# Flamingo cross-attention block on one core: last product scaled from PSUM, 8-bit rounding of activations, other banks for the first gate/up tiles, alternating inner order

## The chip, the core and the metric

The kernel runs on one core of a Trainium2 chip. The metric is the time of one execution on the device in microseconds (us), from repeated runs. Engines: TensorE (PE), its weight load (PEld), VectorE (DVE), ScalarE (ACT), GpSimd (POOL), SyncE (SP). They run side by side and wait for each other on semaphores.

## What is computed

A cross-attention block with a gated residual, then a fake-quantised gated feed-forward block with a gated residual. x is 2048 x 256, the context 1601 x 192, 16 heads of 16, inner width 704.

```python
x = x + tanh(g_xattn[0]) * xattn(layernorm(x), ctx_768, Wq, bq, Wk, bk, Wv, bv, Wo, bo)
x = x + tanh(g_ffn[0]) * ffn(layernorm(x), clip_x, clip_down, w_gate, w_up, w_down)

def _act_fake_quant(x, clip_factor):            # one scale for the whole tensor
    scale = sigmoid(clip_factor) * max(abs(x)) / 127
    return clip(round(x / scale), -128, 127) * scale
def ffn(x, ...):
    xq = _act_fake_quant(x, clip_x[0])
    gate = xq @ quant(w_gate).T ; up = xq @ quant(w_up).T
    h = _act_fake_quant(silu(gate) * up, clip_down[0])
    return h @ quant(w_down).T
```

Each scale needs the maximum of the whole tensor, so the feed-forward part has two barriers: nothing of x may be rounded before the maximum over x is known, and nothing of h before the maximum over h is known.

## The kernel before, in words

**Attention** (up to about 616 us). For 4 blocks of 512 tokens and 4 groups of 4 heads, PE forms scores, ACT exponentiates them, PE multiplies with the values into PSUM bank 3 (`SCR`). For each of the 16 outputs but the last, ACT copies bank 3 to `U` (L712), and POOL multiplies by the inverse sums (L610). The last output is done by DVE in the open: it transposes `U` (L1311), inverts the sums (L1313), transposes back (L1316) and multiplies into `OdT` (L1319), which releases `u_free`; PE then finishes the last four token tiles of the output product (L956 ahead of that release, L1023 behind it).

**Second normalisation and the scale of x.** DVE forms x, its statistics and its maximum (L1223 to L1350), then signals `sc_ready`. Meanwhile PE runs `keep_warm(WARM_X, 0)`, 44 dummy products of 128x128 f32 (L846), in its own queue ahead of everything that follows.

**Rounding x.** xn2(n), n = 0..3, are four quarters of 4 token tiles. Rounding adds and subtracts the constant MAGIC in f32: DVE rounds n = 0 and 2 (L1355), ACT n = 1 and 3 (L760); then DVE subtracts and clips from above into bf16 (L1363) and clips from below (L1364), signalling `f_xq`. PE transposes each quarter into bank 4 + n (L1033), ACT copies quarters 0 and 1 out (L754), DVE quarters 2 and 3 (L1376).

**Gate/up.** 24 tiles k (4 blocks n of 512 tokens, 6 inner tiles i; i = 5 has only 64 rows). PE writes tile k into banks 2(k % 4) and 2(k % 4) + 1 (L1056) once tile k - 4 was read. ACT applies silu (L771); for 15 of the tiles ("pooled") ACT also scales the up part (L773) and POOL multiplies (L626), for the others DVE does both in one instruction (L1386). DVE takes the maximum of every tile (L1393). PE transposes of quarters 1 to 3 are interleaved with tiles 0 to 2: the banks 5 to 7 that they use belong to tiles 2 and 3.

**The scale of h.** DVE reduces (L1395), PE spreads the maximum over the partitions (L1061) between two runs of dummy products (`WARM_H` = 22 and `WARM_D` = 24, L846), DVE forms the scale and signals `sch_ready` (L1402).

**Rounding h, down product.** Block n = 0: DVE rounds inner tiles 0 and 1 (L1407), ACT 2 to 5 (L777), then DVE clips all of it in two passes (L1415, L1416). Blocks 1 to 3: ACT rounds tiles 0 to 2 and 5 (L777), POOL tiles 3 and 4 (L632); ACT clips tiles 0 to 3 and 5 from below (L781) and DVE from above (L1428); DVE clips tile 4 in both passes (L1415, L1416). For each of 16 token tiles t PE then sums 6 products (L1070) into bank t % 6; it waits for the block's `hq_ready` and, from t = 6, for the bank. DVE multiplies by the scales (L1434); for t < 12 POOL adds x (L635), for the last four DVE does (L1437). SP stores each tile (L521). DVE's order is: block 0, block 1, multiply t = 0..3, block 2, multiply 4..7, block 3, multiply 8..11, 12..15.

## Time and profile before

| | |
|---|---|
| runs | 691.65, 692.84, 693.63 us, median 692.84 |
| the profiled execution | 692.01 us, of it the span of the core 689.8 us |
| busy, share of the span | PE 96%, DVE 86%, ACT 76%, POOL 17% |
| mean granted clock of PE | 0.968 of full |
| the chain that ended last | PE 75%, DVE 11%, ACT 7%, issue 4%, DMA 2% |

Times in the rows are microseconds from the start of the span. A row of a timeline gives start, duration, engine, line, operation, output<-input with shapes, and the count of merged instructions; in brackets the idle time of the engine before it and what ended that. About 616 us of the span is attention, which the change touches only at its very end; the last 74 us are a chain of short stages, each of which can be followed instruction by instruction.

### The profile page before, as it was taken

Reading aid. Unit: us, or ns where it says so; the run is one execution under the profiler, and the core shown is the slowest. Engines: PE = TensorE matmul, PEld = TensorE weight load, DVE = VectorE, ACT = ScalarE, POOL = GpSimd, SP = SyncE. Lnnn points to the kernel's source line nnn. Section 1 sums busy time; section 2 is a strip of 40 time slices with the busy share of each in tenths; the row PEclk is TensorE's granted clock in tenths of the full one; section 3 lists DMA queues with packets and bytes.
Section 4 is the critical chain, followed back from the end, with each engine's and each line's share of the span. In section 5 each row is a group of like instructions: output and inputs, shape, how many; then the busy total and the mean of one; then the engine's idle time right before and its main releaser. Section 6 shows DMA issues by size and latency. Waiting matters only on the chain.

```text
span 689.8 us, 13969 instructions
## 1 busy us (share of the span) xinstructions
PE 662.9 (96%) x5609; PEld 323.5 (47%) x5612; DVE 595.7 (86%) x751; ACT 524.4 (76%) x982; POOL 114.1 (17%) x117
## 2 busy tenths in 40 slices
PE   8899699899999999999999999999999999998987
PEld 6454344344444444444444444444444444447474
DVE  6778459999999999999999999999999995688887
ACT  3246458788788888888888888888878887764965
POOL 4614800400000000000000000000000004200845
PEclk9959769999999999999999999999999999999998
DMA  8675600200001010101000100010000001000003
GB/s 210 181 206 188 218 1 3 65 15 26 17 28 29 9 29 17 35 10 36 10 27 11 35 11 27 11 34 12 26 19 2 12 9 54 8 3 1 0 1 123
DMA packets 26994, 30.32 MB, mean 44 GB/s; under 512 B 12001, under 2 KB 18658, under 8 KB 26930
## 3 DMA queue, kind: packets, MB, share of 16 engines
q1 hardware_dynamic: 25330, 26.55, 13.3%
q0 software_dynamic: 560, 2.16, 1.0%
q8 instruction: 44, 0.72, 0.4%
q10 hardware_dynamic: 1040, 0.72, 0.4%
q14 instruction: 20, 0.16, 0.1%
HBM read 17.32 MB, written 7.93 MB: 37 GB/s over the span
## 4 chain that ended last, share of the span: by engine, by line
PE 75%; DVE 11%; ACT 7%; issue 4%; DMA 2%; POOL 0%; ACTq 0%; DVEq 0%; POOLq 0%
PE PS L902 27%; PE PS L891 20%; PE PS L875 16%; DVE mx L1153 5%; ACT probs L721 3%; PE PS L835 2%; PE PS L967 2%; PE PS L802 1%; PE PS L1070 1%; ACT V L771 1%; PE PS L818 1%; PE PS L803 1%; DVE nparts L1170 1%; ACT U L712 1%; DMA q_scr<-probs 1%
## 5 line engine op out<-in xcount | busy, mean ns | idle before, releaser
L721 ACT ACTIVATE probs<-PS 128x512 f32<-128x512 f32 (+1 forms) x832 | 435.8, 601 | 92.0 <-PE PS L891 79.6
L1153 DVE TENSOR_REDUCE mx<-PS 128x2 f32<-128x1024 f32 x384 | 449.7, 1220 | 44.1 <-PE PS L875 34.1
L891 PE MATMUL PS<-QS,KS 64*128 64x512 f32 (+1 forms) x832 | 236.2, 439 | 4.1 <-ACT probs L721 3.3
L902 PE MATMUL PS<-probs,V 128*32 128x384 f32 (+5 forms) x3056 | 236.0, 408 | 0.0
L875 PE MATMUL PS<-KS,QS 64*128 64x512 f32 (+1 forms) x1024 | 189.8, 402 | 5.7 <-DVE mx L1153 4.4
L891 PEld LDWEIGHTS PS<-QS,KS 64*128 64x128 f32 (+1 forms) x832 | 100.7, 183 | 94.0 <-ACT probs L721 75.0
L875 PEld LDWEIGHTS PS<-KS,QS 64*128 64x128 f32 x1024 | 91.1, 189 | 107.3 <-issue 61.6
L902 PEld LDWEIGHTS PS<-probs,V 128*32 128x32 f32 (+1 forms) x3056 | 69.8, 109 | 93.7 <-issue 75.8
L610 POOL TENSOR_TENSOR big<-U,R 128x512 f32<-128x512 f32 x15 | 19.3, 1284 | 422.8 <-DMA R<-r_scr 422.8
L1156 DVE TENSOR_REDUCE mx<-PS 128x8 f32<-128x528 f32 x32 | 21.7, 682 | 13.5 <-PE PS L875 13.5
L846 PE MATMUL PS<-ident 128*128 128x128 f32 x214 | 27.3, 292 | 1.8 <-POOL ident L533 1.8
L846 PEld LDWEIGHTS PS<-ident 128*128 128x128 f32 x214 | 26.8, 207 | 2.6 <-POOL ident L533 1.8
L1056 PE MATMUL PS<-probs,QSf 128*128 128x512 bf16 (+1 forms) x93 | 21.8, 380 | 2.3 <-ACT probs L754 1.3
L626 POOL TENSOR_TENSOR KSf<-V 128x512 f32<-128x512 f32 x15 | 18.8, 1275 | 11.9 <-ACT V L773 11.9
L544 POOL TENSOR_TENSOR probs<-probs 128x512 f32<-128x512 f32 (+2 forms) x11 | 13.0, 1183 | 38.6 <-ACT probs L705 38.5
L1223 DVE SCALAR_TENSOR_TENSOR x_sb<-PS,scal,x_sb 128x512 f32<-128x512 f32 x8 | 5.9, 750 | 14.9 <-PE PS L967 13.3
L1070 PE MATMUL PS<-QSf,big 128*128 128x256 bf16 x96 | 15.4, 295 | 1.9 <-DVE big L1416 1.9
L802 PE MATMUL PS<-big 96*128 96x256 f32 (+1 forms) x26 | 11.9, 549 | 5.4 <-ACT V L658 5.4
L575 POOL TENSOR_SCALAR xn<-xn,winv 128x256 f32<-128x256 f32 (+1 forms) x14 | 7.2, 535 | 58.3 <-DVE winv L1143 58.3
L835 PE MATMUL PS<-big,probs 128*128 128x512 f32 x32 | 15.6, 610 | 1.0 <-ACT big L681 1.0
L771 ACT ACTIVATE V<-PS,winv 128x512 f32<-128x512 f32 (+1 forms) x24 | 16.2, 722 | 0.5 <-PE PS L1056 0.5
L1056 PEld LDWEIGHTS PS<-probs,QSf 128*128 128x128 bf16 (+1 forms) x96 | 8.7, 100 | 14.3 <-issue 3.1
(155 smaller groups left out, 381.9 us busy)
## 6 DMA issues: line engine op xcount, KB each, us to landing
QS<-q_scr SPq DMA_DIRECT2D x42, 128.0 KB
q_scr<-probs SPq DMA_DIRECT2D x7, 512.0 KB, 4.6
KS<-k_scr SPq DMA_DIRECT2D x6, 400.2 KB, 4.4
out<-xn SPq DMA_DIRECT2D x16, 128.0 KB, 1.7
R<-r_scr SPq DMA_DIRECT2D x60, 32.0 KB, 1.8
x_sb<-in_x SPq DMA_DIRECT2D x3, 512.0 KB, 6.5
KS<-probs SPq DMA_DIRECT2D x12, 100.1 KB, 3.0
KS<-probs SPq DMA_DIRECT2D x12, 100.0 KB, 2.4
```

The source lines that it names most:

```text
L610: pool.tensor_tensor(dst, U[:, n % 2, :], R[:, :], ALU.mult).then_inc(u_free, 1)
L721: act.activation(probs[0:r, (i // GH) % PRING, j, :], PS[0:r, score_bank(i), :], ACT.Exp, scale=SCALE).then_inc(exp_done, 1)
L771: act.activation(silu[0:r, k % 4, :], PS[0:r, 2 * (k % 4), :], ACT.Silu, scale=winv[0:r, 0, i:i + 1]).then_inc(silu_ready, 1)
L835: mm = pe.matmul(dst[:, :], wq_sb[:, a, P * m:P * m + P], xnT[:, a, QB * c:QB * c + QB], start=(a == 0), stop=(a == 1))
L846: pe.matmul(PS[:, bank, 0:P], ident[:, :], ident[:, :], start=True, stop=True)
L875: mm = pe.matmul(PS[:, bank + e, k * w:k * w + w], QR[r0:r0 + HALF, g, p, P * t:P * t + P], KR[r0:r0 + HALF, PAIRS * g + p, n0:n0 + w], st ...
L891: pe.matmul(PS[0:r, score_bank(i), :], KR[r0:r0 + HALF, PAIRS * g + p, P * kt:P * kt + r], QR[r0:r0 + HALF, g, p, :], start=True, stop=Tru ...
L902: mm = pe.matmul(PS[32 * j:32 * j + 32, SCR, P * q0:P * q1], V[0:r, kt, GH * g + j, :], probs[0:r, (KT * n + kt) % PRING, j, P * q0:P * q1 ...
L1056: mm = pe.matmul(PS[0:r, 2 * (k % 4) + w, :], wT[:, w, a, P * i:P * i + r], xqT[:, a, QB * n:QB * n + QB], start=(a == 0), stop=(a == 1))
L1070: mm = pe.matmul(PS[:, t % 6, 0:D], hq[0:r, i, P * t:P * t + P], wdT[0:r, i, :], start=(i == 0), stop=(i == IT - 1))
L1153: dve.tensor_reduce(top[:, p, :, t], PS[:, bank:bank + 2, :], AX.X, ALU.max).then_inc(mx_reduced, 1)
L1156: dve.tensor_reduce(top[:, p, :, :], src, AX.X, ALU.max).then_inc(mx_reduced, 1)
```

## The change

Four edits.
1. The last attention output is transposed and multiplied by DVE straight from PSUM bank 3; ACT's copy to `U` for it is gone (L741, L1310 to L1319).
2. x and h are rounded by writing to 8-bit integers (`xi`, `hi`) and then copied to bf16 (`widen_x`, `widen_h`): the passes with MAGIC and both clips are gone. Block 0 of h: DVE rounds inner tiles 0 and 1, ACT 2, 3 and 5, POOL 4. Blocks 1 to 3: ACT rounds 0 to 2 and 5, POOL 3 and 4, and DVE widens all of it, in one instruction over five inner tiles and one for the last.
3. Tiles 0 to 3 of gate/up use banks 0 to 3, each pair twice; from tile 4 on the pair is (k - 2) % 4. So one transposed quarter of x is made ahead of each of the tiles 1, 2 and 3, and DVE copies quarters 1 to 3 out, ACT only quarter 0. Tile 4 waits for all three copies of DVE.
4. For odd t the down product runs through the inner tiles from 5 to 0.

```diff
@@ -24,6 +24,7 @@
...
 I32 = mybir.dt.int32
+I8 = mybir.dt.int8
 F32R = mybir.dt.float32r
@@ -186,8 +187,6 @@
...
         eps_sb = sb("eps_sb", [P, 1])
-        magic = sb("magic", [P, 1])
-        unmagic = sb("unmagic", [P, 1])
         scal = sb("scal", [P, 24])
@@ -212,6 +211,9 @@
...
         xqT = probs[:].rearrange("p a b n -> p (a b n)").bitcast(BF16)[:, TOK * D:2 * TOK * D].rearrange("p (a n) -> p a n", a=HALVES)
+        hi = probs[:].rearrange("p a b n -> p (a b n)")[:, 4096:4096 + IT * NQ // 4].bitcast(I8).rearrange("p (i n) -> p i n", i=IT)
+        xi = probs[:].rearrange("p a b n -> p (a b n)")[:, 4096 + IT * NQ // 4:4096 + IT * NQ // 4 + TOK * D // 4].bitcast(I8).rearrange(
+            "p (t d) -> p t d", t=TOK)
         qs = QSf[:, :]
@@ -320,12 +322,24 @@
...
-        LENT, LOWERED = 3, 4
+        LENT = 3
         OWN = 2
...
+        def gu_pair(k):
+            return k % 2 if k < 4 else (k - 2) % 4
+        def gu_bank(k):
+            return 2 * gu_pair(k)
+        def gu_before(k):
+            return max([q for q in range(k) if gu_pair(q) == gu_pair(k)], default=None)
@@ -582,9 +596,7 @@
...
                     const(10, pool.tensor_copy(identb[:, :], ident[:, :]))
-                    pool.memset(R[:, :], 1.0)
-                    pool.memset(magic[:, :], MAGIC)
-                    const(11, pool.memset(unmagic[:, :], QMAX + 1 - MAGIC))
+                    const(11, pool.memset(R[:, :], 1.0))
                     pool.wait_ge(evac, at[("t", 1, 1)] + 1)
@@ -627,9 +639,10 @@
...
             pool.wait_ge(sch_ready, 1)
-            for n in range(1, NB):
-                h = hid[:, LENT:IT - 1, QB * n:QB * n + QB]
-                pool.tensor_scalar(h, h, col(INVH), MAGIC, ALU.mult, ALU.add).then_inc(hp_ready, 1)
+            for n in range(NB):
+                i0 = LENT + 1 if n == 0 else LENT
+                pool.tensor_scalar(hi[:, i0:IT - 1, QB * n:QB * n + QB], hid[:, i0:IT - 1, QB * n:QB * n + QB], col(INVH), 0.0,
+                                   ALU.mult, ALU.add).then_inc(hp_ready, 1)
             for t in range(TOK - 4):
@@ -738,7 +751,6 @@
...
                 exp_tile(i)
-            output_out(NB - 1, NG - 1)
@@ -757,9 +769,8 @@
...
                     act.wait_ge(xn2_ready, 2)
-                act.activation(xn2(n), xn2(n), ACT.Identity, scale=col(INVX), bias=magic[:, 0:1]).then_inc(f_u, 1)
-            for n in range(2):
-                turned_x(n)
+                act.activation(xi[:, 4 * n:4 * n + 4, :], xn2(n), ACT.Identity, scale=col(INVX)).then_inc(f_u, 1)
+            turned_x(0)
             act.wait_ge(scales_ready, 1)
@@ -768,30 +779,17 @@
...
                     tile_formed(act, k - 4)
-                act.activation(silu[0:r, k % 4, :], PS[0:r, 2 * (k % 4), :], ACT.Silu, scale=winv[0:r, 0, i:i + 1]).then_inc(silu_ready, 1)
+                act.activation(silu[0:r, k % 4, :], PS[0:r, gu_bank(k), :], ACT.Silu, scale=winv[0:r, 0, i:i + 1]).then_inc(silu_ready, 1)
                 if k in POOLED:
-                    act.activation(upb[0:r, k % 4, :], PS[0:r, 2 * (k % 4) + 1, :], ACT.Identity, scale=winv[0:r, 1, i:i + 1]).then_inc(up_ready, 1)
+                    act.activation(upb[0:r, k % 4, :], PS[0:r, gu_bank(k) + 1, :], ACT.Identity, scale=winv[0:r, 1, i:i + 1]).then_inc(up_ready, 1)
             act.wait_ge(sch_ready, 1)
             def round_h(n, r, i0, i1):
-                h = hid[0:r, i0:i1, QB * n:QB * n + QB]
-                act.activation(h, h, ACT.Identity, scale=scal[0:r, INVH:INVH + 1], bias=magic[0:r, 0:1]).then_inc(hu_ready, 1)
-            def lower_clip_h(n, r, i0, i1):
-                act.activation(hq[0:r, i0:i1, QB * n:QB * n + QB], hid[0:r, i0:i1, QB * n:QB * n + QB], ACT.Relu,
-                               bias=unmagic[0:r, 0:1]).then_inc(hl_ready, 1)
+                act.activation(hi[0:r, i0:i1, QB * n:QB * n + QB], hid[0:r, i0:i1, QB * n:QB * n + QB], ACT.Identity,
+                               scale=scal[0:r, INVH:INVH + 1]).then_inc(hu_ready, 1)
...
-                i0, i1 = (OWN, IT - 1) if n == 0 else (0, LENT)
-                round_h(n, P, i0, i1)
+                round_h(n, P, *((OWN, LENT + 1) if n == 0 else (0, LENT)))
                 round_h(n, ILAST, IT - 1, IT)
-                if n:
-                    act.wait_ge(hu_ready, 2 * n + 2)
-                    lower_clip_h(n, P, 0, LENT)
-                    act.wait_ge(hp_ready, n)
-                    lower_clip_h(n, P, LENT, LOWERED)
-                    lower_clip_h(n, ILAST, IT - 1, IT)
@@ -1040,34 +1038,32 @@
...
                 r = irows(i)
-                if k == 1:
-                    turn_x(1)
-                    turn_x(2)
-                if k == 2:
-                    turn_x(3)
-                if k in (0, 2):
-                    pe.wait_ge(turned_act, 1 if k == 0 else 2)
-                if k == 2:
-                    pe.wait_ge(turned_dve, 2)
-                if k >= 4:
-                    tile_read(pe, k - 4)
+                if 1 <= k <= 3:
+                    turn_x(k)
+                if k == 0:
+                    pe.wait_ge(turned_act, 1)
+                if k == 4:
+                    pe.wait_ge(turned_dve, 3)
+                if gu_before(k) is not None:
+                    tile_read(pe, gu_before(k))
                 for w in range(2):
                     for a in range(HALVES):
-                        mm = pe.matmul(PS[0:r, 2 * (k % 4) + w, :], wT[:, w, a, P * i:P * i + r], xqT[:, a, QB * n:QB * n + QB], start=(a == 0), stop=(a == 1))
+                        mm = pe.matmul(PS[0:r, gu_bank(k) + w, :], wT[:, w, a, P * i:P * i + r], xqT[:, a, QB * n:QB * n + QB], start=(a == 0), stop=(a == 1))
                 mm.then_inc(gu_mm, 1)
             tile_read(pe, NB * IT - 4)
-            keep_warm(WARM_H, 0)
+            keep_warm(WARM_H, gu_bank(NB * IT - 4))
             pe.wait_ge(spread_ready, 1)
...
             for t in range(TOK):
-                pe.wait_ge(hq_ready, 4 * (t // 4) + 2)
+                pe.wait_ge(hq_ready, 4 + 2 * (t // 4))
                 if t >= 6:
                     pe.wait_ge(y_tmp, t - 5)
-                for i in range(IT):
+                for k in range(IT):
+                    i = k if t % 2 == 0 else IT - 1 - k
                     r = irows(i)
-                    mm = pe.matmul(PS[:, t % 6, 0:D], hq[0:r, i, P * t:P * t + P], wdT[0:r, i, :], start=(i == 0), stop=(i == IT - 1))
+                    mm = pe.matmul(PS[:, t % 6, 0:D], hq[0:r, i, P * t:P * t + P], wdT[0:r, i, :], start=(k == 0), stop=(k == IT - 1))
                 mm.then_inc(d_mm, 1)
@@ -1307,8 +1303,8 @@
...
             n = NB * NG - 1
-            dve.wait_ge(u_ready, n + 2)
-            dve.transpose(UT[:, :], U[:, n % 2, :]).then_inc(u_ch, 1)
+            dve.wait_ge(probs_free, KT * n + KT + PRING)
+            dve.transpose(UT[:, :], PS[:, SCR, :]).then_inc(u_ch, 1)
             dve.wait_ge(u_ch, 1)
@@ -1316,7 +1312,7 @@
...
             dve.wait_ge(odd_free, 2 * NB)
-            dve.tensor_tensor(OdT[:, 1, :], U[:, 1, :], R[:, :], ALU.mult).then_inc(u_free, 1)
+            dve.tensor_tensor(OdT[:, 1, :], PS[:, SCR, :], R[:, :], ALU.mult).then_inc(u_free, 1)
@@ -1351,27 +1347,23 @@
...
             def round_x(n):
-                chained[0] += 1
-                dve.tensor_scalar(xn2(n), xn2(n), col(INVX), MAGIC, ALU.mult, ALU.add).then_inc(stat_ch, 1)
-            def clip_x(n):
+                link(dve.tensor_scalar(xi[:, 4 * n:4 * n + 4, :], xn2(n), col(INVX), None, ALU.mult))
+            def widen_x(n):
...
                     dve.wait_ge(f_u, n // 2 + 1)
-                else:
-                    dve.wait_ge(stat_ch, chained[0])
-                link(dve.tensor_scalar(xq[:, 4 * n:4 * n + 4, :], xn2(n), -MAGIC, QMAX, ALU.add, ALU.min))
-                dve.tensor_scalar(xq[:, 4 * n:4 * n + 4, :], xq[:, 4 * n:4 * n + 4, :], -QMAX - 1, None, ALU.max).then_inc(f_xq, 1)
+                dve.tensor_copy(xq[:, 4 * n:4 * n + 4, :], xi[:, 4 * n:4 * n + 4, :]).then_inc(f_xq, 1)
             round_x(0)
-            clip_x(0)
+            widen_x(0)
             dve.tensor_scalar(winv[:, 0:2, :], wsc[:, 0:2, :], col(SX), None, ALU.mult).then_inc(scales_ready, 1)
-            clip_x(1)
+            widen_x(1)
             round_x(2)
-            clip_x(2)
-            clip_x(3)
-            for n in range(2, 4):
+            widen_x(2)
+            widen_x(3)
+            for n in range(1, 4):
                 dve.wait_ge(tr_mm, n + 1)
@@ -1383,7 +1375,7 @@
...
                     dve.wait_ge(silu_ready, k + 1)
-                    dve.scalar_tensor_tensor(hid[0:r, i, QB * n:QB * n + QB], PS[0:r, 2 * (k % 4) + 1, :], winv[0:r, 1, i:i + 1],
+                    dve.scalar_tensor_tensor(hid[0:r, i, QB * n:QB * n + QB], PS[0:r, gu_bank(k) + 1, :], winv[0:r, 1, i:i + 1],
                                              silu[0:r, k % 4, :], ALU.mult, ALU.mult).then_inc(h_ready, 1)
@@ -1401,31 +1393,17 @@
...
-            def round_h(n, i0, i1):
-                chained[0] += 1
-                h = hid[:, i0:i1, QB * n:QB * n + QB]
-                dve.tensor_scalar(h, h, col(INVH), MAGIC, ALU.mult, ALU.add).then_inc(stat_ch, 1)
-                dve.wait_ge(stat_ch, chained[0])
-            def clip_h(n):
-                q = lambda r, i0, i1: hq[0:r, i0:i1, QB * n:QB * n + QB]
-                def both(r, i0, i1):
-                    link(dve.tensor_scalar(q(r, i0, i1), hid[0:r, i0:i1, QB * n:QB * n + QB], -MAGIC, QMAX, ALU.add, ALU.min))
-                    dve.tensor_scalar(q(r, i0, i1), q(r, i0, i1), -QMAX - 1, None, ALU.max).then_inc(hq_ready, 1)
-                if n == 0:
-                    dve.wait_ge(hu_ready, 1)
-                    both(P, 0, IT - 1)
-                    dve.wait_ge(hu_ready, 2)
-                    both(ILAST, IT - 1, IT)
-                else:
-                    dve.wait_ge(hp_ready, n)
-                    both(P, LOWERED, IT - 1)
-                    for k, (r, i0, i1) in enumerate(((P, 0, LENT), (P, LENT, LOWERED), (ILAST, IT - 1, IT))):
-                        dve.wait_ge(hl_ready, 3 * n - 2 + k)
-                        dve.tensor_scalar(q(r, i0, i1), q(r, i0, i1), 2 * QMAX + 1, -QMAX - 1, ALU.min, ALU.add).then_inc(hq_ready, 1)
+            def widen_h(n, r, i0, i1):
+                dve.tensor_copy(hq[0:r, i0:i1, QB * n:QB * n + QB], hi[0:r, i0:i1, QB * n:QB * n + QB]).then_inc(hq_ready, 1)
+            def widen_rows(n):
+                dve.wait_ge(hp_ready, n + 1)
+                dve.wait_ge(hu_ready, 2 * n + 1)
+                widen_h(n, P, 0, IT - 1)
+                dve.wait_ge(hu_ready, 2 * n + 2)
+                widen_h(n, ILAST, IT - 1, IT)
@@ -1436,15 +1414,21 @@
...
-            round_h(0, 0, OWN)
-            clip_h(0)
+            link(dve.tensor_scalar(hi[:, 0:OWN, 0:QB], hid[:, 0:OWN, 0:QB], col(INVH), None, ALU.mult))
+            widen_h(0, P, 0, OWN)
+            dve.wait_ge(hu_ready, 1)
+            widen_h(0, P, OWN, LENT + 1)
+            dve.wait_ge(hp_ready, 1)
+            widen_h(0, P, LENT + 1, IT - 1)
+            dve.wait_ge(hu_ready, 2)
+            widen_h(0, ILAST, IT - 1, IT)
             link(dve.tensor_scalar(wrow, wrow, col(SH), None, ALU.mult))
-            clip_h(1)
+            widen_rows(1)
             for n in range(NB):
...
                 if n + 2 < NB:
-                    clip_h(n + 2)
+                    widen_rows(n + 2)
```

## Rows read from the trace of the kernel before

**Rows 1.** The chain that ended last, in order of time: start, us, what ran.
```profile
616.08 3.65 PE PS L956 x16
619.73 0.88 PE PS L1023 x4
...
656.58 0.75 DVE KSf L1386
...
686.41 0.42 DVE xn L1437
```

**Rows 2.** Timeline, end of attention, ACT and DVE (columns as told above).
```profile
615.46 1.37 DVE L1217 TENSOR_SCALAR big<-x_sb,mv,rstd 128x256 f32<-128x256 f32 x4
616.15 0.60 ACT L712 ACTIVATE U<-PS 128x512 f32<-128x512 f32 x1 [3.15 <-PE PS L902]
...
618.56 0.69 DVE L1319 TENSOR_TENSOR big<-U,R 128x512 f32<-128x512 f32 x1
```

**Rows 3.** Timeline of PE from 621 us to the end.
```profile
621.30 9.99 PE L846 MATMUL PS<-ident 128*128 128x128 f32 x88
631.47 0.61 PE L1033 MATMUL PS<-identb,probs 128*128 128x128 bf16 x8 [0.19 <-DVE probs L1364]
633.42 0.81 PE L1056 MATMUL PS<-probs,QSf 128*128 128x512 bf16 x3 [1.34 <-ACT probs L754]
...
663.11 5.52 PE L846 MATMUL PS<-ident 128*128 128x128 f32 x48
670.54 15.38 PE L1070 MATMUL PS<-QSf,big 128*128 128x256 bf16 x96 [1.90 <-DVE big L1416]
```

**Rows 4.** Groups by line and shape, DVE, 600 to 664 us: count, busy us, mean ns.
```profile
L1363 DVE TENSOR_SCALAR probs<-big 128x1024 bf16<-128x1024 f32 x3 | 2.1, 691 | 0.1
L1364 DVE TENSOR_SCALAR probs<-probs 128x1024 bf16<-128x1024 bf16 x4 | 1.7, 427 | 0.1
...
L1376 DVE COPY probs<-PS 128x1024 bf16<-128x1024 bf16 x2 | 1.4, 688 | 0.4 <-PE PS L1033 0.4
```

**Rows 5.** Timeline of ACT, 630 to 640 us.
```profile
630.48 1.23 ACT L760 ACTIVATE xn<-xn,magic,scal 128x1024 f32<-128x1024 f32 x1
...
635.64 0.68 ACT L771 ACTIVATE V<-PS,winv 128x512 f32<-128x512 f32 x1
...
639.24 0.69 ACT L771 ACTIVATE V<-PS,winv 128x512 f32<-128x512 f32 x1 [0.18 <-PE PS L1056]
```

**Rows 6.** Timeline of DVE, 664 to 682 us, some of its instructions one by one.
```profile
664.20 0.75 DVE L1407 TENSOR_SCALAR KSf<-KSf,scal 128x1024 f32<-128x1024 f32 x1
665.92 2.66 DVE L1415 TENSOR_SCALAR big<-KSf 128x2560 bf16<-128x2560 f32 x1 [0.96 <-ACT KSf L777]
668.61 1.23 DVE L1416 TENSOR_SCALAR big<-big 128x2560 bf16<-128x2560 bf16 x1
...
671.45 0.68 DVE L1428 TENSOR_SCALAR big<-big 128x1536 bf16<-128x1536 bf16 x1
...
676.11 0.70 DVE L1416 TENSOR_SCALAR big<-big 128x512 bf16<-128x512 bf16 x1
...
682.09 1.73 DVE L1434 TENSOR_TENSOR xn<-PS,QSf 128x256 f32<-128x256 f32 x5
```

**Rows 7.** Timeline of POOL in the same stretch, some of its instructions one by one.
```profile
664.22 1.64 POOL L632 TENSOR_SCALAR KSf<-KSf,scal 128x1024 f32<-128x1024 f32 x1 [5.17 <-DVEq L1402]
...
666.95 2.08 POOL L632 TENSOR_SCALAR KSf<-KSf,scal 128x1024 f32<-128x1024 f32 x1
...
675.82 0.84 POOL L635 TENSOR_TENSOR xn<-xn,x_sb 128x256 f32<-128x256 f32 x1 [0.78 <-DVE xn L1434]
678.21 0.72 POOL L635 TENSOR_TENSOR xn<-xn,x_sb 128x256 f32<-128x256 f32 x1 [1.55 <-DVE xn L1434]
```

**Rows 8.** Groups by line and shape, POOL, 560 to 690 us: count, busy us, mean ns.
```profile
L579 POOL TENSOR_SCALAR xn<-xn 128x1536 bf16<-128x1536 f32 x1 | 1.5, 1481 | 0.1
L577 POOL TENSOR_SCALAR xn<-xn 128x1536 f32<-128x1536 f32 x1 | 1.5, 1472 | 0.1
```

## The prediction

> **What bounds the kernel now.** I read the chain of waits first. All edits lie in the last 74 us, and there the chain is a string of short stages on changing engines [rows 1]; the busy shares of the whole span say nothing about them. For each stage I then looked at the timeline of the engine that the chain names, and at that of the engine next in line, to see what is late next if the first gets faster. Four things are to be seen.
> (a) At the end of attention the chain is on PE, not on the last attention output: PE runs L956 and then L1023 from 619.73 [rows 1].
> (b) From 621.30 PE works off 88 passes of dummy products and is through at 631.29, 0.19 before the first rounded quarter of x arrives [rows 3]. It does the same behind the maximum of h: 663.11 + 5.52 = 668.63, then idle for 1.90 until the clipped block 0 arrives [rows 3]. The dummies are in PE's own queue, so no speed of the rounding moves these two ends relative to what went before them.
> (c) In gate/up ACT is without a gap from tile 3 on: silu of tile 3 starts at 639.24, released by PE [rows 5]. DVE's last stretch from tile 20 on follows ACT's pace [rows 1].
> (d) In the down product DVE ends at 686.83 [rows 1] and PE at 670.54 + 15.38 = 685.92 [rows 3]: both are nearly full, so both must be followed.
>
> **Edit 1, last output from PSUM: 0.** ACT's copy ends at 616.75, but DVE is held by L1217 until 615.46 + 1.37 = 616.83 anyway [rows 2], so DVE can't start its transpose earlier than before. It ends its last multiply at 618.56 + 0.69 = 619.25 [rows 2], and PE is busy with L956 until 619.73 [rows 1]. That cover of 0.48 us also hides two reads from PSUM in place of SBUF, should they be slower: 512 columns that cost 0.69 would have to cost 0.24 more each. What ACT issues behind the removed copy is a table load that nobody waits for.
>
> **Edits 2 and 3 up to the maximum of h: -1.2.** Two instructions of 1024 columns stand for three. Rounding f32 to 8 bits has its nearest row in f32 to bf16, 0.69; widening 8 bits to bf16 has two neighbours, 0.69 with an f32 source and 0.43 with a bf16 source [rows 4]. I take 0.69 for both, since one side is not 16-bit in either; the bound above is one column per DVE cycle, about 1.2, as L1319, which goes at that pace, took 0.69 for 512 columns [rows 2]. So the first quarter is there at 629.38 + 2 x 0.69 + 0.05 = 630.8, in place of 631.34. PE is busy with dummies until 631.29, so of 0.5 us only 0.17 counts: L1033 starts at 631.30, not 631.47 [rows 3]. ACT has its own two roundings behind it by then (630.48 + 1.23 = 631.71 [rows 5], before the transposes end at 631.9). With its 0.61 and the 1.34 of ACT's copy behind it [rows 3] tile 0 starts at 633.25 and is done some 0.8 later, at 634.05. ACT used to copy quarter 1 next, 1.0 us and the wait for it, and began silu at 635.64 [rows 5]; now it begins at 634.06. From here PE sets the pace: four products of a tile take 0.86 and eight transposes 0.46 (20.09 us for 86 products, less waits, and 0.61 with its latency [rows 3]). Tile 1 is done at 634.05 + 1.32 = 635.4, tile 2 at 636.7, tile 3 at 638.0. Before, ACT got tile 3 at 639.24 [rows 5]. Tile 4 waits for DVE's third copy: the transposes end at 637.12, the copy takes 0.69 [rows 4], 637.8, just in time. The banks used twice cost nothing: tile 2 needs tile 0 read, which ACT has done at 635.2, before PE gets there at 635.8. ACT is then gapless from 638.0, 1.2 us earlier. DVE enters its loop at 638.0 where before it started tile 2 at 639.2, so it isn't behind ACT, and it has some 0.3 us of idle per three tiles to catch up. All up to `sch_ready` moves by -1.2. With 1.2 us for each 8-bit instruction, tile 3 comes at 638.4: -0.8. If the widening takes 0.43, nothing more is won, since the dummies bound it: -1.2.
>
> **Edit 2, block 0 of h: about -0.1.** Times here are on the old scale; the 1.2 goes off at the end. DVE has five instructions now: round 2 tiles, widen 2, 2, 1 and 1. Alone that would be 0.69 + 0.67 + 0.67 + 0.41 + 0.41 = 2.85, done at 667.1. But PE's dummies end at 668.63 [rows 3], so at most 1.9 us can be had. And DVE isn't alone. POOL rounds at the same time, four instructions where there were three. The rows show these two engines taking turns: L1416 with 512 columns, some 0.29 when POOL is idle (0.43 for 1024 [rows 4], less 0.13), took 0.70 at 676.11, that is until POOL's addition ended at 675.82 + 0.84 = 676.66, and 0.15 more [rows 6, 7]. L1416 over 2560 columns at 668.61 ended 0.81 behind POOL's last rounding (666.95 + 2.08 = 669.03) [rows 6, 7]. POOL in turn needed 0.91 after DVE let go at 664.95, and 0.45 in the other case, 669.03 against 668.58 [rows 6, 7]. An engine that waits gets its turn ahead of the other's next instruction. So the new sequence is: DVE rounds until 664.89; POOL's 512 columns until 665.4; DVE widens, 0.67, 666.1; POOL 0.92, 667.0; DVE 0.67, 667.7; POOL 0.92, 668.6; DVE 0.41, 669.0; POOL 0.92, 669.9; DVE 0.41, 670.35. Before, the block was ready at 670.49. With POOL's shorter turn of 0.45 the end is 668.65. I take 0.92, the turn whose beginning can be seen in the row.
> The Trainium skill, "SBUF — State Buffer", section "SBUF: two separate sides", says that VectorE in a two-port mode and GpSimd hold a shared port for a whole instruction, and the other blocks. By that rule the gain of this stage is the small one; the two waits above agree.
>
> **Edits 2 and 4, down product: +0.15.** S is the end of block 0. DVE has to do: L1442 0.34; three times the widening of five tiles and of the last; 16 multiplies; four additions. L1428 over three rows of 512 took 0.68 where one pass at four columns per cycle is 0.54 with its start: an odd number of rows isn't split evenly [rows 6]. Five rows at two columns per cycle then take as long as six: 1.6 + 0.14 = 1.74. L1415 over five rows fits, 2.66 with 0.93 of waiting for POOL [rows 6]. The last tile costs 0.40. Multiplies cost 0.35 each when they queue (five in 1.73 [rows 6]), a multiply with its addition 0.85. Together 0.34 + 3 x 2.14 + 12 x 0.35 + 4 x 0.85 = 14.4. Blocks 2 and 3 meet POOL's additions, 0.72 each [rows 7]; two instructions of each block wait 0.4 to 0.6, 2.1 in all. End at S + 16.5. Before it was 686.83 - 670.49 = 16.35: less work on DVE, since ACT clipped from below, but 1.9 us of waiting for PE. PE isn't late now: at 15.38 / 16 = 0.96 per token tile [rows 3] tile 3 is done at S + 3.9, when DVE has just queued for it (0.34 + 2.14 + 3 x 0.35 = 3.5), and later ones wait for DVE: block 2 is there at S + 7.0, block 3 at S + 11.7, tile 15 at S + 15.6. So the alternating order (edit 4), whatever it saves PE, is covered, unless DVE gets quicker.
> The Trainium skill, "VectorE: DVE Perf Modes", section "What auto-detection actually checks", gives pairs of packed values only where every tensor is 16-bit, and two ports for any single source in SBUF. That speaks against the change: the clip of bf16 went at up to four columns per cycle, the widening from 8 bits at two. Rows agree for bf16 (0.43 for 1024 columns against 0.69); no row shows 8 bits.
>
> **Sum.** -1.2 - 0.1 + 0.15, about -1.2 us against the profiled execution of 692.01. That one lies 0.8 below the median of the runs, 692.84; set against the median the sum is 691.6, and I lean by 0.1 to the side of the shorter turns: 691.5.
>
> **Rivals.**
> *Turns don't bite.* If POOL's turn is 0.45, or DVE keeps the port between queued instructions, block 0 is ready at 668.65, PE goes on without a gap, and the waits among blocks 2 and 3 halve: -1.2 - 1.85 - 0.9 = -3.9, 688.9. For it speaks the 0.45 at 669.03, against it the five waits of DVE.
> *8 bits go at one column per cycle.* Then DVE needs no turn with POOL: block 0 at 668.9, and each later block 2.8 + 0.66. S + 0.34 + 3 x 3.46 + 4.2 + 3.4 = S + 18.3 = 687.2, less 0.8: -0.4, 692.4. No row of 8 bits excludes it.
> *POOL is slow at writing 8 bits* (the other side). The place is `hi` of inner tiles 3 and 4, on which all widening of block 0 waits in turn. f32 to bf16 costs POOL no more than f32 to f32, 1.48 against 1.47 for 1536 columns [rows 8], so this needs a cost of the integer form. Block 0 has 3.5 such turns; what the other stages bring is gone when each turn grows by 1.2 / 3.5 = 0.35, that is from 1.45 us per 1024 columns. At twice the cost, block 0 is ready at 673.7: +3.3 + 0.15 - 1.2 = +2.2, 695.0.
> *The integers don't shorten anything* would be the second rival again; that the change leaves ACT's copy on the path is excluded by [rows 2].
>
> **How the numbers follow.** Chances: forecast 0.48 (690.7 to 692.3), turns don't bite 0.28, one column per cycle 0.12, POOL slow 0.12. A measurement of this kernel can tell about 0.3%, 2.1 us, from no change. Of the forecast's own range a fifth lies beyond it (0.10), of the first rival nearly all (0.26): faster 0.36. Of the slow POOL about half, and a little for the scatter of runs: slower 0.07. Same: 0.57. The range leaves out the slow POOL and the far end of the first rival: 688.8 to 693.2.
>
> **What would show it.** DVE's L1363 successors at 0.69 and f_xq before the dummies end; silu of tile 0 behind tile 0 at once, of tile 3 about 1.2 us earlier; widening of 1024 columns in block 0 lasting 1.5 us with waits for POOL; PE's gap before L1070 about 1.7 us; widening of five tiles 1.74; and no wait of DVE for L1070. A gap of 0 there means the first rival, widening of 2.8 the second, POOL's turns of 1.5 and more the third. The prediction is wrong if a price of an 8-bit form is far from 0.69 on any of the three engines, or if the turns are taken otherwise.

## The result and the profile after

The changed kernel takes 688.12 us (median of 8 runs, 686.87 to 689.52), the kernel before 692.17 us (8 runs, 691.16 to 693.63). The ratio is 0.9938 (95% interval 0.9924 to 0.9951). It is 4.05 us or 0.6% faster, clear of the noise, where I had forecast 1.3 and given a range that ended at 688.8. The time is near that of the first rival, "turns don't bite" (688.9), to which I had given 0.28.

The profiled execution took 688.97 us, its span is 687.1. Where the time went is best counted from the end of attention, the start of the 88 passes of dummy products: 621.30 before [rows 3], 621.49 after. In these two traces and the eleven of my experiments it lies between 619.93 and 623.05 with attention untouched, so this point carries most of the scatter, and what comes behind it hardly any.

| us from the start of the dummies | before | after | change |
|---|---|---|---|
| DVE's first rounding of h starts | 42.90 | 41.56 | -1.34 |
| block 0 of h ready (DVE ends it) | 49.19 | 45.44 | -3.75 |
| TensorE starts the down product | 49.24 | 45.84 | -3.40 |
| DVE's last addition ends | 65.53 | 60.89 | -4.64 |
| POOL's last addition ends | 64.44 | 61.48 | -2.96 |
| end of the span | 68.50 | 65.61 | -2.89 |

So three stages gave 1.3, 2.4 and 0.9 us on DVE, and 1.75 came back behind DVE's last instruction. The other 1.1 us between 2.9 and 4.05 isn't in any stage that the change touches, except for two small memsets; more on it below. Without it the time would lie inside the range.

Of the chain of the kernel after, in order of time, these pieces matter:

```profile
621.65 9.82 PE PS L844 x88
631.47 0.46 PE PS L1031 x8
...
637.14 3.34 PE PS L1051 x14
...
663.84 2.53 DVE big L1398 x3
...
666.93 1.06 DVE QSf L1426
668.02 2.58 DVE big L1398 x2
...
671.32 8.19 POOL xn L648 x8
679.51 0.86 POOLq L145
680.37 2.59 POOL xn L648 x3
```

Against [rows 1], the last engine in the chain isn't DVE any more but POOL, with its additions of x. Timeline of TensorE of the kernel after, the rows that answer to [rows 3]:

```profile
621.49 9.99 PE L844 MATMUL PS<-ident 128*128 128x128 f32 x88
631.31 0.61 PE L1031 MATMUL PS<-identb,probs 128*128 128x128 bf16 x8
633.26 0.81 PE L1051 MATMUL PS<-probs,QSf 128*128 128x512 bf16 x3 [1.34 <-ACT probs L766]
...
661.97 5.52 PE L844 MATMUL PS<-ident 128*128 128x128 f32 x48
667.33 3.20 PE L1066 MATMUL PS<-QSf,big 128*128 128x256 bf16 x24
670.96 9.86 PE L1066 MATMUL PS<-QSf,big 128*128 128x256 bf16 x72 [0.43 <-DVE big L1398]
```

The gap of 1.90 ahead of the down product is gone: block 0 of h is ready at 666.93, before the dummies end. Timelines of DVE and POOL of the kernel after, some of their instructions one by one, answering to [rows 6] and [rows 7]:

```profile
663.05 0.75 DVE L1417 TENSOR_SCALAR probs<-KSf,scal 128x1024 int8<-128x1024 f32 x1
663.84 0.99 DVE L1398 CAST big<-probs 128x1024 bf16<-128x1024 int8 x1
664.75 0.68 DVE L1398 CAST big<-probs 128x1024 bf16<-128x1024 int8 x1
665.35 1.26 DVE L1398 CAST big<-probs 128x512 bf16<-128x512 int8 x1
666.53 0.40 DVE L1398 CAST big<-probs 64x512 bf16<-64x512 int8 x1
666.86 1.12 DVE L1426 TENSOR_SCALAR QSf<-QSf,scal 128x256 f32<-128x256 f32 x1
668.02 2.56 DVE L1398 CAST big<-probs 128x2560 bf16<-128x2560 int8 x1
...
672.15 1.74 DVE L1398 CAST big<-probs 128x2560 bf16<-128x2560 int8 x1
```

```profile
663.07 1.21 POOL L644 TENSOR_SCALAR probs<-KSf,scal 128x512 int8<-128x512 f32 x1 [5.17 <-DVEq L1394]
664.27 2.06 POOL L644 TENSOR_SCALAR probs<-KSf,scal 128x1024 int8<-128x1024 f32 x1
...
666.31 1.53 POOL L644 TENSOR_SCALAR probs<-KSf,scal 128x1024 int8<-128x1024 f32 x1
...
672.00 1.95 POOL L648 TENSOR_TENSOR xn<-xn,x_sb 128x256 f32<-128x256 f32 x1
...
675.46 1.81 POOL L648 TENSOR_TENSOR xn<-xn,x_sb 128x256 f32<-128x256 f32 x1
...
678.78 0.72 POOL L648 TENSOR_TENSOR xn<-xn,x_sb 128x256 f32<-128x256 f32 x1
```

To be seen here: the 8-bit forms have about the prices that I took (0.75 and 0.69 for 1024 columns, 1.74 for five rows of 512). The second widening of block 0, from 664.75 to 665.43, doesn't wait at all, though a rounding of POOL has been standing since 664.27 and ends only at 666.33, 2.06 long. The fourth, at 666.53, goes ahead of a POOL instruction that has been standing since 666.31. But POOL does get in ahead of the third (1.26 us for 512 columns) and of the scaling of the row (L1426, 1.12 us), and both of these stand in the queue like the two others: each starts by the trace before the one ahead of it has ended. And in blocks 2 and 3 it is POOL that waits: an addition of 0.72 takes 1.95 and 1.81 while DVE widens.

### The profile page after: what moved, and what is told of

The parts are those of the page before. It is cut to its first block, busy times and chain, and to the rows that moved or that the text cites. A ratio compares the mean times of both kernels' runs of the same rounds, so it can differ in the third digit from the quotient of the medians.

```text
span 687.1 us, 13944 instructions
## 1 busy us (share of the span) xinstructions
PE 660.5 (96%) x5609; PEld 323.0 (47%) x5612; DVE 594.0 (86%) x739; ACT 513.3 (75%) x971; POOL 117.7 (17%) x116
## 4 chain that ended last, share of the span: by engine, by line
PE 77%; DVE 9%; ACT 5%; issue 3%; POOL 2%; DMA 2%; ACTq 0%; POOLq 0%; DVEq 0%
PE PS L900 27%; PE PS L889 20%; PE PS L873 16%; DVE mx L1149 5%; ACT probs L734 3%; PE PS L1051 3%; PE PS L833 2%; PE PS L965 2%; POOL xn L648 2%; PE PS L844 2%; PE PS L800 1%; PE PS L816 1%; PE PS L801 1%; ACT U L725 1%; DMA probs<-in_WkT 1%
## 5 line engine op out<-in xcount | busy, mean ns | idle before, releaser
L671 ACT ACTIVATE V<-PS 128x256 f32<-128x256 f32 (+1 forms) x13 | 5.0, 383 | 13.4 <-PE PS L801 13.4
L1385 DVE TENSOR_REDUCE hmx<-KSf 128x1 f32<-128x512 f32 (+1 forms) x24 | 14.9, 672 | 0.0
```

## The experiments

All are compared with the same kernel before, in five rounds each; the ratios have an interval of 0.12 to 0.25% on each side. Differences of 1 us stand out better in the trace, counted from the start of the dummies to the end of the span ("tail": 68.50 before, 65.61 changed).

**Edit 1 undone.**
```diff
                 exp_tile(i)
+            output_out(NB - 1, NG - 1)
...
-            dve.wait_ge(probs_free, KT * n + KT + PRING)
-            dve.transpose(UT[:, :], PS[:, SCR, :]).then_inc(u_ch, 1)
+            dve.wait_ge(u_ready, n + 2)
+            dve.transpose(UT[:, :], U[:, n % 2, :]).then_inc(u_ch, 1)
...
-            dve.tensor_tensor(OdT[:, 1, :], PS[:, SCR, :], R[:, :], ALU.mult).then_inc(u_free, 1)
+            dve.tensor_tensor(OdT[:, 1, :], U[:, 1, :], R[:, :], ALU.mult).then_inc(u_free, 1)
```


> The changed kernel with edit 1 undone: ACT copies the last attention output to U and DVE works from there. My theory: nothing, within 0.3 us of the changed kernel, since DVE is held by the second normalisation until the copy is done and TensorE's own queue hides the rest. Rival: the copy was on the path; then 0.6 us more, L1021 starts later after the end of attention.

Measured: 688.87 us, ratio 0.9951 (0.9932 to 0.997); tail 65.53. DVE's transpose takes 0.71 from SBUF as from PSUM, and starts 0.77 us behind TensorE's first product for the output here, 0.74 in the changed kernel. The edit is worth nothing, as expected.

**Edit 3 undone.**
```diff
         def gu_pair(k):
-            return k % 2 if k < 4 else (k - 2) % 4
+            return k % 4
...
-                if 1 <= k <= 3:
-                    turn_x(k)
+                if k == 1:
+                    turn_x(1)
+                    turn_x(2)
+                if k == 2:
+                    turn_x(3)
-                if k == 0:
-                    pe.wait_ge(turned_act, 1)
-                if k == 4:
-                    pe.wait_ge(turned_dve, 3)
+                if k in (0, 2):
+                    pe.wait_ge(turned_act, 1 if k == 0 else 2)
+                if k == 2:
+                    pe.wait_ge(turned_dve, 2)
...
-            turned_x(0)
+            for n in range(2):
+                turned_x(n)
...
-            for n in range(1, 4):
+            for n in range(2, 4):
                 dve.wait_ge(tr_mm, n + 1)
```


> The changed kernel with edit 3 undone: tiles 0 to 3 use eight banks, quarters 1 and 2 of x are turned ahead of tile 1, ACT copies quarter 1 out. My theory: of the 1.2 us gained up to the maximum of h, 1.0 to 1.1 belongs to the banks and only 0.15 to the 8-bit rounding of x, so this kernel is 1.1 us slower than the changed one, and silu of tile 3 starts 1.1 us later. Rival: the gain is that of the shorter rounding; then within 0.3.

Measured: 689.36 us, ratio 0.9964 (0.9951 to 0.9976); tail 66.54. DVE's first rounding of h starts 42.54 us after the dummies, against 41.56 changed and 42.90 before. So the banks are worth 0.98 and the 8-bit rounding of x, with what goes with it, 0.36: the split is as expected, the small part a little larger.

**Edit 4 undone.**
```diff
-                    i = k if t % 2 == 0 else IT - 1 - k
+                    i = k
```


> The changed kernel with edit 4 undone: every token tile of the down product runs through the inner tiles forward. TensorE then stops 0.21 us ahead of the 64-row weights 16 times, not 8. My theory: TensorE's four token tiles take 3.46 us at full clock and DVE's cycle of widening and four multiplies 3.47, so nearly all is hidden: 0 to 0.6 us slower. Rival: TensorE sets the end; then 8 times 0.21, 1.7 us slower.

Measured: 688.11 us, ratio 0.9937 (0.9919 to 0.9955); tail 65.53. TensorE now runs almost without a gap, and DVE doesn't notice. Timeline of TensorE and DVE of this kernel:

```profile
666.69 14.07 PE L1066 MATMUL PS<-QSf,big 128*128 128x256 bf16 x96
```
```profile
670.18 1.40 DVE L1412 TENSOR_TENSOR xn<-PS,QSf 128x256 f32<-128x256 f32 x4
671.51 2.07 DVE L1398 CAST big<-probs 128x2560 bf16<-128x2560 int8 x2
```

With alternating order the 24 products of a block take 3.20, forward 14.07 / 4 = 3.5, which is what DVE needs for widening and four multiplies, 2.07 + 1.40. The edit saves TensorE time that it then waits. It was worth nothing here.

**DVE waits for the end of each widening.** This is the test of the step that failed.
```diff
+            widened = [0]
...
+                widened[0] += 1
                 dve.tensor_copy(hq[0:r, i0:i1, QB * n:QB * n + QB], hi[0:r, i0:i1, QB * n:QB * n + QB]).then_inc(hq_ready, 1)
+                dve.wait_ge(hq_ready, widened[0])
```


> The changed kernel, but DVE waits for the end of each widening of h before it takes the next instruction. It tests why block 0 was ready 2.3 us earlier after the scale than I forecast. Theory: DVE keeps the turn when its next instruction is already queued, and my sum let POOL in after each. Then POOL gets in between here: block 0 is ready 6 us after the scale in place of 4.0, TensorE has a gap of 1 to 2 us before the down product, 1 to 2 us slower in all. Rival: POOL's own pace or the prices of the 8-bit forms made the difference; then only the waits count, 8 times 0.04, 0.3 us.

Measured: 689.85 us, ratio 0.9963 (0.9948 to 0.9978); tail 66.96, 1.35 more than the changed kernel. Block 0 is ready 5.8 us after DVE's first rounding starts, not 3.9. Timelines of this kernel, the widenings of block 0, then TensorE, then POOL's additions of the first four tiles:

```profile
663.49 1.49 DVE L1401 CAST big<-probs 128x1024 bf16<-128x1024 int8 x1
...
665.02 1.22 DVE L1401 CAST big<-probs 128x512 bf16<-128x512 int8 x1
...
666.27 1.22 DVE L1401 CAST big<-probs 64x512 bf16<-64x512 int8 x1
```
```profile
667.55 6.25 PE L1066 MATMUL PS<-QSf,big 128*128 128x256 bf16 x48 [1.44 <-DVE big L1401]
```
```profile
670.67 3.76 POOL L648 TENSOR_TENSOR xn<-xn,x_sb 128x256 f32<-128x256 f32 x4 [3.45 <-DVE xn L1416]
```

This is the kernel that my sum described: every widening of block 0 waits for one instruction of POOL, and TensorE has a gap of 1.44 us. The only edit is a wait for DVE's own last instruction. Where POOL is idle, in block 1, that wait costs 0.11 us: the next instruction starts 0.03 behind the end of the last one and not 0.08 ahead of it. The three such waits within block 0 make 0.3 of the 1.9 us by which it is later; the rest is two more turns of POOL. So with the wait POOL gets in at every step. Without it, in the changed kernel, DVE went ahead of a standing POOL at two steps of four, and the same two in the traces of the five other kernels here in which POOL rounds all of its tiles by 8 bits (edit 1, 3 or 4 undone, stores from ACT's queue, memsets back). An instruction of DVE that is already standing is thus needed for going ahead, but it isn't enough: what lets POOL in at the two other steps stays open. The rival, that the prices or POOL's pace made the difference, falls.

**The kernel before with more dummy products.**
```diff
-WARM, WARM_MOVE, WARM_X, WARM_H, WARM_D = 14, 3, 44, 22, 24
+WARM, WARM_MOVE, WARM_X, WARM_H, WARM_D = 14, 3, 44, 22, 33
```


> The kernel before, with 33 dummy products in place of 24 behind the maximum of h, so that TensorE has no gap of 1.9 us before the down product. It prices the half clock that TensorE showed there for some 3 us. Theory: DVE waited 1.9 us for TensorE at half clock; with the clock kept this goes, 1.0 to 1.5 us faster than before. Rival: DVE was full anyway, as my sum had it; then within 0.4 us of before.

Measured: 691.55 us, ratio 1.0003 (0.9987 to 1.0019); tail 68.45. The gap is closed, TensorE starts at 672.27. Its granted clock, the number behind those of the five engines in the table of stretches, was 0.50 in the kernel before some 4 us after the start of the down product, that is 1.2 GHz, after an idle stretch of 1.9 us ahead of it; here, without that idle stretch, it is 1.00. The idle stretch alone doesn't decide it: the kernel with the rounding of h as before, told below, has the same gap of 1.90, down product from 668.85, and is granted 1.00 until 682. What lowered the clock is not shown. One stretch of each, the kernel before first, this one second, that one last (columns: us, busy time and count of PE, PEld, DVE, ACT, POOL, clock, DMA share, GB/s):

```profile
674.00:675.00 1.00, 1.00 (x6) 0.45 (x4) 0.23 (x1) 1.00 (x1) 1.00 (x2) 0.50 0.38 130
```
```profile
675.00:676.00 1.00, 1.00 (x9) 0.62 (x8) 0.56 (x2) 0.97 (x2) 1.00 (x2) 1.00 0.00 0
```
```profile
672.00:673.00 1.00, 1.00 (x10) 0.53 (x9) 0.86 (x3) 0.97 (x2) 1.00 (x2) 1.00 0.11 39
```

DVE's wait for TensorE shrinks from 1.9 to 0.44. And nothing is won, for another engine is late then. Timeline of DVE of this kernel:

```profile
682.36 0.91 DVE L1428 TENSOR_SCALAR big<-big 128x1536 bf16<-128x1536 bf16 x2 [1.19 <-ACT big L781]
683.58 0.28 DVE L1428 TENSOR_SCALAR big<-big 64x512 bf16<-64x512 bf16 x1 [0.32 <-ACT big L781]
```

Each of ACT's blocks is 2.36 of rounding and 2.80 of clipping, three of them without a gap: the clip of block 3 comes no earlier, 57.7 us from the dummies in both kernels. My theory (1.0 to 1.5 us) was wrong, the rival's number right, but not its reason: DVE wasn't full (it waited 1.19 and 0.32 us for ACT), ACT was a third limit at the same height. So the half clock of the down product isn't where the change got its time.

**ACT rounds all of h, POOL none.**
```diff
-            for n in range(NB):
-                i0 = LENT + 1 if n == 0 else LENT
-                pool.tensor_scalar(hi[:, i0:IT - 1, QB * n:QB * n + QB], ...).then_inc(hp_ready, 1)
...
-                round_h(n, P, *((OWN, LENT + 1) if n == 0 else (0, LENT)))
+                round_h(n, P, *((OWN, IT - 1) if n == 0 else (0, IT - 1)))
...
-                dve.wait_ge(hp_ready, n + 1)
...
-            dve.wait_ge(hp_ready, 1)
```


> The changed kernel, but ACT rounds the inner tiles 3 and 4 of h too, and POOL none. Theory: the waits of DVE behind block 0 (0.8 in the scaling of the row, 0.85 in the widening of block 1) are turns of POOL and go: 0.8 to 1.3 us faster than the changed kernel. Rival: ACT is then late with block 1; then the same or slower.

Measured: 686.06 us, ratio 0.9914 (0.9893 to 0.9935), 2.1 below the changed kernel; tail 63.95, 1.66 less, more than the 0.8 to 1.3 of my theory. Timeline of DVE of this kernel:

```profile
662.29 2.12 DVE L1394 CAST big<-probs 128x1024 bf16<-128x1024 int8 x4
664.34 0.34 DVE L1420 TENSOR_SCALAR QSf<-QSf,scal 128x256 f32<-128x256 f32 x1
666.06 2.08 DVE L1394 CAST big<-probs 128x2560 bf16<-128x2560 int8 x2 [1.38 <-ACT probs L783]
```

The four widenings take 2.12 without POOL (3.09 with it) and the scaling of the row 0.34 (1.12): these were POOL's turns. Part goes to the rival, ACT is 1.38 late with block 1, and the five-row widening of block 2 now waits 0.51 for an addition of POOL (2.25 in place of 1.74), so DVE's end moves by 0.7 only (60.17 from the dummies). The rest of the 1.66 is POOL: its additions start earlier and end at 59.89, not 61.48.

**The last four stores from ACT's queue.**
```diff
-            for t in range(TOK):
-                if t < TOK - 4:
-                    sp.wait_ge(y_ready, t + 1)
-                else:
-                    sp.wait_ge(y_last, t - TOK + 5)
+            for t in range(TOK - 4):
+                sp.wait_ge(y_ready, t + 1)
                 sp.dma_start(out[P * t:P * t + P, :], xn[:, t, :]).then_inc(stored, 16)
...
                 round_h(n, ILAST, IT - 1, IT)
+            for t in range(TOK - 4, TOK):
+                act.wait_ge(y_last, t - TOK + 5)
+                act.dma_start(out[P * t:P * t + P, :], xn[:, t, :]).then_inc(stored, 16)
```


> The changed kernel, but the last four token tiles are stored from ACT's queue, not behind the twelve others on SP's. In the changed kernel POOL's additions end at 682.97, after DVE's last at 682.38, and four stores still queue behind the one that waits for POOL: 4.7 us from DVE's last to the end, 3.0 before the change. Theory: this queue is the new end, 1.3 to 2.2 us faster. Rival: the time is that of the transfers themselves; then within 0.4.

Measured: 687.28 us, ratio 0.9938 (0.9915 to 0.9961); tail 63.61, 2.0 less than the changed kernel, though POOL's end is where it was (61.45, against 61.48). The median is 0.84 lower and the ratio to the kernel before of its session the same, so the runs by themselves don't show the gain; the trace of the stage does, and so does the kernel with both improvements, told below, beside the one in which ACT rounds all of h. Issues of the stores, changed kernel first, then this one:

```profile
672.07 13.21 SPq L535 DMA_DIRECT2D out<-xn  x16
```
```profile
679.99 2.94 ACTq L792 DMA_DIRECT2D out<-xn  x4
672.24 11.26 SPq L532 DMA_DIRECT2D out<-xn  x12
```

In the changed kernel SP issues until 685.28: the store of token tile 11 waits for POOL until 682.97, and the four tiles that DVE finished between 679.8 and 682.38 stand behind it and follow at intervals of 0.38 to 0.49, the last of them until 2.9 us after DVE was done. With two queues both are through by 683.5.

**The rounding of h as before.** All passes with MAGIC and the clips for h return (the lines of the kernel before, L1404 to L1428, L774 to L794, L630 to L632), the other edits stay.

> The changed kernel with the rounding of h as before (MAGIC and clips); x by 8 bits, the banks, PSUM and the alternating order stay. Theory: only the 1.2 to 1.3 us up to the maximum of h are left of the gain, plus at most 0.5 of the alternating order, so 1.2 to 1.8 us faster than before and 2.3 to 2.9 slower than the changed one. Rival: the alternating order carries part of the gain in the down product; then 2.5 us or more faster than before.

Measured: 690.00 us, ratio 0.9976 (0.9962 to 0.9989); tail 67.12, 1.38 less than before. The gain of 1.36 up to the maximum of h is all there (first rounding at 41.54), block 0 again takes 6.3 us with the gap of 1.90 in TensorE, and nothing else is won. So the 8-bit rounding of h carries the other 1.5 us of the tail, after what is given back at its end. From here to the changed kernel I had expected 2.3 to 2.9 us; it is 1.5 by the tail and 1.9 by the medians. I had taken it from the 4.05 of the medians, of which 1.1 lies in no stage.

**Both improvements together.** ACT rounds all of h and stores the last four tiles: the two diffs above in one kernel.

> The changed kernel with both: ACT rounds the inner tiles 3 and 4 of h, and stores the last four token tiles. Counted from the end of attention (the start of the first 44 dummy products), the changed kernel took 65.6 us, the first of these alone 63.95, the second alone 63.6. Theory: the two limits are different ones, DVE's work and the queue of stores, so they add: 62.3 to 62.9 us. Rival: both only took the same queue away; then 63.6, no better than one.

Measured: 684.25 us, ratio 0.9886 (0.9861 to 0.991), 7.6 us below the kernel before of the same session (691.84); tail 62.39. Of 1.66 + 2.00 = 3.66, 3.22 is there, within what was expected of two separate limits, and 1.8 us less in the median than ACT's rounding alone.

**POOL rounds two tiles of one block, fewer dummies.** As the last, with
```diff
...
+            pool.tensor_scalar(hi[:, LENT:IT - 1, QB:2 * QB], hid[:, LENT:IT - 1, QB:2 * QB], col(INVH), 0.0, ...)
...
-                round_h(n, P, *((OWN, IT - 1) if n == 0 else (0, IT - 1)))
+                round_h(n, P, *((OWN, IT - 1) if n == 0 else (0, LENT if n == 1 else IT - 1)))
...
+                if n == 1:
+                    dve.wait_ge(hp_ready, 1)
...
-WARM, WARM_MOVE, WARM_X, WARM_H, WARM_D = 14, 3, 44, 22, 24
+WARM, WARM_MOVE, WARM_X, WARM_H, WARM_D = 14, 3, 44, 22, 18
```


> As the one before, but POOL rounds inner tiles 3 and 4 of block 1 of h, so that DVE doesn't wait 1.4 us there for ACT, and 18 dummy products in place of 24 behind the maximum of h. Theory: DVE's work sets the end and gets 0.5 to 1.2 us less waiting, one turn of POOL in block 0 may take some back: 61.5 to 62.4 us from the end of attention. Rival: POOL's one turn costs as much as ACT's lateness did; then 62.3 to 62.9.

Measured: 684.36 us, ratio 0.9884 (0.9865 to 0.9904); tail 61.57. By the trace it is 0.82 better than the last, as expected: DVE's wait of 1.38 for ACT is gone, and one turn of POOL makes the four widenings 2.67 in place of 2.12. The run changes two things at once; the fewer dummies let TensorE start the down product 0.75 earlier, and what that alone is worth wasn't tested. By the medians the two can't be told apart, and both are clearly faster than the changed kernel.

**The unused memsets back.**
```diff
+        magic = sb("magic", [P, 1])
+        unmagic = sb("unmagic", [P, 1])
...
+                    pool.memset(magic[:, :], MAGIC)
+                    const(11, pool.memset(unmagic[:, :], QMAX + 1 - MAGIC))
```


> The changed kernel with the two small tensors of MAGIC and their memsets on POOL put back, unused. From the end of attention the change saves 2.9 us by the profiles, and the medians say 4.05. Theory: the other 1.1 us is scatter of the attention part, and this kernel takes the time of the changed one within 0.7 us, and the same 65.6 us from the end of attention. Rival: the memsets delay the start of attention; then 1 us slower than the changed kernel, with the same 65.6.

Measured: 689.35 us, ratio 0.9955 (0.9939 to 0.9972); tail 65.58. The tail is the same, the median is 1.2 above that of the changed kernel in its own session, and their intervals overlap. Taking the tail from the median leaves 623.8 here and 622.5 for the changed kernel; for the others that keep the memsets it leaves 623.4, 623.1 and 622.9, and for those without them 623.3, 622.8, 622.6, 622.9, 622.1, 623.7, 621.9 and 622.8. The means are 0.6 apart with a scatter of 0.5 on either side. So neither my theory nor its rival is settled: some tenths may come from the start of the kernel, the rest of the 1.1 us is scatter.

## Why the prediction was wrong

**What bounds the kernel**: right in all four readings, with (b) a little off: the first transpose came 10.17 after the start of the dummies before and 9.82 after, 0.35 and not 0.17 earlier, as the 9.99 of the dummies includes some 0.17 in which the next product can already start. The same holds for their second run, 661.97 + 5.52 = 667.49 with the down product at 667.33.

**Edit 1, 0**: right; undone, the tail stays at 65.53. DVE was held by the second normalisation as said.

**Edits 2 and 3 up to the maximum of h, -1.2**: right, -1.34. The terms held one by one: f32 to 8 bits 0.75 (taken 0.69), widening 0.69, tile 0 at 633.26 - 0.19 = 633.07 on the old scale (forecast 633.25), silu of tile 3 at 638.04 - 0.19 = 637.85 (forecast 638.0), with the wait of ACT on TensorE that marks it:

```profile
638.04 0.69 ACT L782 ACTIVATE V<-PS,winv 128x512 f32<-128x512 f32 x1 [0.62 <-PE PS L1051]
```

**Edit 2, block 0 of h, -0.1: this is the step that failed.** I let POOL in after each of DVE's instructions: "An engine that waits gets its turn ahead of the other's next instruction". From the first rounding to the end of block 0 that gave 670.35 - 664.20 = 6.15; it took 3.88. The sentence rested on rows of the kernel before in which POOL, in fact, did get its turn, but I didn't ask whether DVE had its next instruction standing there. In the changed kernel DVE's widenings come without a wait for each other, and DVE goes on ahead of a standing POOL twice in block 0 (664.75 and 666.53), though not ahead of the third widening. With a wait put between them it took 5.8, close to the forecast 6.15, and TensorE's gap was 1.44. The price of one turn, 0.92, was right (0.90 from 665.43 to 666.33); their number, four, was wrong: block 0 saw one whole turn and that of the 512 columns. The two turns too many are 1.8 of the 2.3 us.
The rule of the Trainium skill, "SBUF — State Buffer", section "SBUF: two separate sides", that the port is held for a whole instruction, agrees with the waits of block 0 (the widening at 663.84 ends 0.55 behind POOL's 664.28, the one at 665.35 ends 0.28 behind 666.33). Behind DVE's instructions over five rows of 512 it doesn't hold to their end: POOL's rounding ended 0.45 behind the clip that ended at 668.58 [rows 6, 7], where a turn takes 0.90 elsewhere, and the two long additions of 0.72 ended some 0.05 behind the widenings of blocks 2 and 3 (673.95 against 673.89, 677.27 against 677.22). So the 0.45 that I set aside belongs, it seems, to the five rows; no run tests that. What I had built on the rule, who is next, was mine, and no row showed it.

**Down product, +0.15**: measured -0.89 on DVE. The work was sized right: 2.07 for a block (forecast 2.14), 0.35 a multiply. The waits were not: forecast 2.1 in blocks 2 and 3, measured none there, but 0.78 in the scaling of the row (1.12 against 0.34) and 0.82 in block 1 (2.56 against 1.74), both for POOL's roundings, which had been kept waiting in block 0, and some 0.1 in each of the four last additions. It is the same kind of wrong step: in blocks 2 and 3 the waits fell to POOL. Why DVE's five-row widening got the port there at once, and not in block 2 of the kernel in which ACT rounds all of h, isn't shown.

**What was left out**: the end. I followed DVE and TensorE, and took POOL's additions and SP's stores as hidden. POOL, now the one who waits, ends 0.6 behind DVE, and SP's stores are in order. From DVE's last to the end of the span it is 4.72 us, before it was 2.97. The forecast had no term for that, +1.75 (with the last four stores on another queue 2.0 us go), and it partly cancels the two misses: -2.4 and -0.9 in place of -0.1 and +0.15, then +1.75. Together the stages gave -2.89, where I had forecast -1.2.

**Edit 4, 0**: right by the experiment: 65.53 against 65.61. TensorE has time to spare either way.

**The rivals.** "Turns don't bite" comes nearest, but its time, 688.9, is met in part by luck: it is -3.9, and the stages gave -2.89, the other 1.1 us being outside them. Of its two conditions POOL's turn of 0.45 isn't what happened in block 0 (0.90), and DVE's keeping the port happened at two steps of four. Its block 0 at 668.65 is 4.45 after the first rounding, measured 3.88; its waits of half size, 1.05 in blocks 2 and 3, measured none there and 1.6 ahead of them. One column per cycle is excluded by 0.69 for 1024 columns. POOL slow at 8 bits is excluded too: 512 columns end 0.48 behind DVE's rounding, 1024 columns 0.90 behind DVE's widening. The rule of the Trainium skill, "VectorE: DVE Perf Modes", section "What auto-detection actually checks", that pairs need every tensor to be 16-bit, holds for this trace: widening from 8 bits takes 0.69, as f32 to bf16 does [rows 4], not the 0.43 of bf16.

The range was too narrow rather than the chances wrongly ordered: the rival's condition was one that I could name, but not read off, and the rows that spoke against it were of another situation.

## What to carry to other kernels

When two engines exclude each other, don't count their instructions in turn: ask at each end whether the next instruction of the same engine is already standing, with no wait of its own. If it isn't, the other engine got in every time here; if it is, it got in at two steps of four, so forecast a range. A wait for the engine's own last result, put in or left out, moved 1.4 us here. And when a stage gets faster, follow every engine to the last store: the delay that DVE shed went to POOL's additions, and from there into one queue of stores in which finished tiles stood behind an unfinished one.

## What the runs showed of the hardware that I had not expected

DVE can keep the port over an instruction of POOL that has been standing for 0.5 us, when its own next one follows at once, but does so at two of four such steps; POOL's instruction of some 1.1 us then lasts 2.06, and an addition of 0.72 beside a widening of five rows lasts 1.95. The 8-bit forms cost about as much as the others: DVE 0.75 to write and 0.69 to read 1024 columns, against 0.69 for f32 to bf16 [rows 4]; ACT 1.15 for 1024 columns to 8 bits, against 1.23 in f32 [rows 5]; POOL 1.15, against 1.12. TensorE at half clock for some 3 us cost nothing in the kernel before, as ACT's clips came no earlier.
